# Probabilities of the first self-attention handled by four heads at a time in place of two, and the query's rounding written in other passes

### Which function is being tuned?

```python
def _fq_sym(x, axis):
    s = jnp.max(jnp.abs(x), axis=axis, keepdims=True) / 127.0
    s = jnp.maximum(s, 1e-08)
    q = jnp.clip(jnp.round(x / s), -127.0, 127.0) * s
    return x + jax.lax.stop_gradient(q - x)

def _fq_unsigned(x, axis):
    s = jnp.max(x, axis=axis, keepdims=True) / 255.0
    s = jnp.maximum(s, 1e-08)
    q = jnp.clip(jnp.round(x / s), 0.0, 255.0) * s
    return x + jax.lax.stop_gradient(q - x)
...
q = (x @ Wq + bq).reshape(1, B * N, H, hd)
kv = (cond @ Wkv + bkv).reshape(1, -1, 2, H, hd)
...
q = _fq_sym(q * scale, axis=-1); k = _fq_sym(k, axis=-1); v = _fq_sym(v, axis=2)
attn = jnp.einsum('bhqd,bhkd->bhqk', q, k)
attn = jax.nn.softmax(attn.astype(jnp.float32), axis=-1)
attn = _fq_unsigned(attn, axis=-1)
out = jnp.einsum('bhqk,bhkd->bqhd', attn, v)
return out @ Wp + bp
```

### Which lines change?

`HQ` is the number of groups of four heads in a tile. Scores, maxima and exponentials stay in groups of two heads; rounding, transposition, the copy out of PSUM and weighing go by four. The buffers of the exponentials, the rounded and the transposed probabilities double in size (still two of each), and a PSUM buffer of transposed probabilities is filled fully where it was filled by half. Exponentials go on where the rounding of two groups earlier is done. The loops of TensorE, ScalarE and VectorE are ordered anew. The queries' scale is made by two small passes in place of four, and the rounding of the queries (scale, add and subtract a large constant, clip) is put into three passes in another way: a two-input pass multiplies by SCALE and the reciprocal, a second two-input pass clips above and adds the constant, which it now reads from a tile, and the pass that writes BF16 subtracts it and clips below.

```diff
--- before.py
+++ after.py
@@ -339,6 +339,7 @@
 
     EPS = 1e-5
     HG = HEADS1 // 2
+    HQ = HG // 2
     QH = HEADS1 // 2
     SCALE = 1.0 / HD1 ** 0.5
     ROUND = 1536.0
@@ -374,18 +375,18 @@
         xT_hi, xT_lo = m.sb("xT_hi", [P, KB, P], F32R), m.sb("xT_lo", [P, KB, P], F32R)
         q_f = m.sb("q_f", [P, D])
         q_am, q_r = m.sb("q_am", [P, HEADS1]), m.sb("q_r", [P, HEADS1])
-        q_t = m.sb("q_t", [P, HEADS1])
+        magic = m.sb("magic", [P, 1])
         q_s = [m.sb(f"q_s{i}", [P, HEADS1]) for i in range(2)]
         q_rep = m.sb("q_rep", [P, HEADS1, 3, HD1], BF16)
         qT = [m.sb(f"qT{i}", [P, HEADS1, P], BF16) for i in range(2)]
         nmax = m.sb("nmax", [P, HEADS1])
         mx = m.sb("mx", [P, HEADS1])
         den, rden = [m.sb(f"den{i}", [P, HEADS1]) for i in range(2)], m.sb("rden", [P, HEADS1])
-        e_f = m.sb("e_f", [P, 2, 2, KEYS])
-        p_q = m.sb("p_q", [P, 2, 2, KEYS], FP16)
+        e_f = m.sb("e_f", [P, 2, 4, KEYS])
+        p_q = m.sb("p_q", [P, 2, 4, KEYS], FP16)
         ident_h = m.sb("ident_h", [P, P], FP16)
         level, minus = m.sb("level", [P, 1]), m.sb("minus", [P, P], BF16)
-        pT = m.sb("pT", [P, 2, 2, 2, P], BF16)
+        pT = m.sb("pT", [P, 2, 4, 2, P], BF16)
         o_f = m.sb("o_f", [P, D])
         oT_hi, oT_lo = m.sb("oT_hi", [P, KB, P], F32R), m.sb("oT_lo", [P, KB, P], F32R)
         y = m.sb("y", [P, D])
@@ -395,7 +396,7 @@
         qT_ps = m.ps("qT_ps", [P, QH, P], BF16)
         y_ps = m.ps("y_ps", [P, D])
         s_ps = [m.ps(f"s_ps{i}", [P, 2, KEYS]) for i in range(2)]
-        pT_ps = [m.ps(f"pT_ps{i}", [P, 2, 2, 2 * P], FP16) for i in range(2)]
+        pT_ps = [m.ps(f"pT_ps{i}", [P, 4, 2, P], FP16) for i in range(2)]
         o_ps = m.ps("o_ps", [P, D])
         ident_ready, xT_split, x_added = m.sem("ident_ready"), m.sem("xT_split"), m.sem("x_added")
         mw_hi, mw_ready = m.sem("mw_hi"), m.sem("mw_ready")
@@ -544,15 +545,15 @@
                                             start=True, stop=True)
                 last.then_inc(scored, 1)
 
-            def transpose_p(t, g):
+            def transpose_p(t, c):
                 if not exists(t):
                     return
-                v = t * HG + g
+                v = t * HQ + c
                 pe.wait_ge(rounded, v + 1)
                 wait(pe, pT_ready, v - 1)
-                for i in range(2):
+                for i in range(4):
                     for kt in range(2):
-                        last = nc.tensor.transpose(pT_ps[g % 2][:, i, kt, 0:P], p_q[:, g % 2, i, kt * P:(kt + 1) * P],
+                        last = nc.tensor.transpose(pT_ps[c % 2][:, i, kt, :], p_q[:, c % 2, i, kt * P:(kt + 1) * P],
                                                    ident_h[:, :])
                 last.then_inc(pT_done, 1)
 
@@ -561,19 +562,19 @@
                 for kt in range(2):
                     nc.tensor.matmul(o_ps[:, :], minus[:, :], v_int[:, kt, :], start=(kt == 0), stop=False)
 
-            def weigh(t, g):
+            def weigh(t, c):
                 if not exists(t):
                     return
-                v = t * HG + g
+                v = t * HQ + c
                 pe.wait_ge(pT_ready, v + 1)
-                if g == 0:
+                if c == 0:
                     sum_values(t)
-                for i in range(2):
-                    h = 2 * g + i
+                for i in range(4):
+                    h = 4 * c + i
                     for kt in range(2):
-                        last = nc.tensor.matmul(o_ps[:, h * HD1:(h + 1) * HD1], pT[:, g % 2, i, kt, :],
+                        last = nc.tensor.matmul(o_ps[:, h * HD1:(h + 1) * HD1], pT[:, c % 2, i, kt, :],
                                                 v_int[:, kt, h * HD1:(h + 1) * HD1], start=False,
-                                                stop=(g == HG - 1 and i == 1 and kt == 1))
+                                                stop=(c == HQ - 1 and i == 3 and kt == 1))
                 last.then_inc(pv_done, 1)
 
             def transpose_o(t):
@@ -599,41 +600,33 @@
 
             pe.wait_ge(ident_ready, 9)
             for n in range(TILES + 4):
-                transpose_p(n - 4, 6)
                 score(n - 3, 2)
-                transpose_p(n - 4, 7)
+                transpose_p(n - 4, 3)
                 project(n - 1, (1,))
                 score(n - 3, 3)
-                weigh(n - 4, 5)
+                weigh(n - 4, 2)
+                weigh(n - 4, 3)
                 transpose_p(n - 3, 0)
-                weigh(n - 4, 6)
-                weigh(n - 4, 7)
-                transpose_p(n - 3, 1)
                 score(n - 3, 4)
                 transpose_o(n - 4)
                 score(n - 3, 5)
                 project(n - 1, (2,))
-                transpose_p(n - 3, 2)
+                score(n - 3, 6)
+                transpose_p(n - 3, 1)
                 weigh(n - 3, 0)
-                score(n - 3, 6)
-                transpose_p(n - 3, 3)
-                weigh(n - 3, 1)
                 project_out(n - 4, (0,))
                 transpose_q(n - 2, 0)
                 score(n - 3, 7)
                 project(n - 1, (3,))
-                weigh(n - 3, 2)
-                weigh(n - 3, 3)
+                weigh(n - 3, 1)
                 project_out(n - 4, (1,))
-                transpose_p(n - 3, 4)
                 project_out(n - 4, (2,))
                 score(n - 2, 0)
-                transpose_p(n - 3, 5)
+                transpose_p(n - 3, 2)
                 transpose_q(n - 2, 1)
                 score(n - 2, 1)
                 project(n, (0,))
                 project_out(n - 4, (3,))
-                weigh(n - 3, 4)
 
         @block.scalar
         def _(act):
@@ -652,22 +645,22 @@
                 if g == 0:
                     wait(act, rden_ready, t - 1)
                 act.wait_ge(nmax_ready, v + 1)
-                wait(act, rounded, v - 1)
+                wait(act, rounded, v // 2 - 1)
                 for i in range(2):
                     h = 2 * g + i
-                    last = nc.scalar.activation(e_f[:, g % 2, i, :], s_ps[g % 2][:, i, :], ACT.Exp,
+                    last = nc.scalar.activation(e_f[:, g // 2 % 2, h % 4, :], s_ps[g % 2][:, i, :], ACT.Exp,
                                                 bias=nmax[:, h:h + 1], scale=q_s[par][:, h:h + 1],
                                                 accum_out=den[par][:, h:h + 1])
                 last.then_inc(exped, 1)
 
-            def copy_p(t, g):
+            def copy_p(t, c):
                 if not exists(t):
                     return
-                v = t * HG + g
+                v = t * HQ + c
                 act.wait_ge(pT_done, v + 1)
                 wait(act, pv_done, v - 1)
-                nc.scalar.activation(pT[:, g % 2, :, :, :].rearrange("p i k c -> p (i k) c"),
-                                     pT_ps[g % 2][:, :, :, 0:P].rearrange("p i k c -> p (i k) c"), ACT.Relu,
+                nc.scalar.activation(pT[:, c % 2, :, :, :].rearrange("p i k c -> p (i k c)"),
+                                     pT_ps[c % 2][:, :, :, :].rearrange("p i k c -> p (i k c)"), ACT.Relu,
                                      bias=level[:, 0:1], scale=-1.0).then_inc(pT_ready, 1)
 
             def copy_o(t):
@@ -682,23 +675,19 @@
                 nc.scalar.copy(w[0][:, k, :], src[:, k, :]).then_inc(mw_hi, 1)
             for n in range(TILES + 2):
                 exponentials(n - 1, 1)
-                copy_p(n - 2, 6)
-                copy_p(n - 2, 7)
+                copy_p(n - 2, 3)
                 copy_q(n - 1, 1)
                 exponentials(n - 1, 2)
                 exponentials(n - 1, 3)
+                copy_o(n - 2)
                 copy_p(n - 1, 0)
-                copy_o(n - 2)
+                exponentials(n - 1, 4)
+                exponentials(n - 1, 5)
                 copy_p(n - 1, 1)
-                exponentials(n - 1, 4)
-                copy_p(n - 1, 2)
-                exponentials(n - 1, 5)
-                copy_p(n - 1, 3)
                 copy_q(n, 0)
                 exponentials(n - 1, 6)
                 exponentials(n - 1, 7)
-                copy_p(n - 1, 4)
-                copy_p(n - 1, 5)
+                copy_p(n - 1, 2)
                 exponentials(n, 0)
             R.normalise(act, 0)
 
@@ -719,29 +708,28 @@
             def scale_q(t):
                 if not exists(t):
                     return
-                head.settle()
-                head(nc.vector.tensor_scalar(q_t[:, :], q_am[:, :], SCALE / 127.0, 1e-8, ALU.mult, ALU.max))
                 wait(dve, exped, (t - 1) * HG)
                 head.settle()
-                head(nc.vector.tensor_scalar(q_s[t % 2][:, :], q_t[:, :], 1.0, None, ALU.mult))
-                head(nc.vector.reciprocal(q_r[:, :], q_t[:, :]))
+                head(nc.vector.tensor_scalar(q_s[t % 2][:, :], q_am[:, :], SCALE / 127.0, 1e-8, ALU.mult, ALU.max))
                 head.settle()
```

(33 more changed lines are left out.)

### What does the profiler show before the change?

One profiled execution on the slowest core, in us unless ns is written; L12 is line 12 of the kernel. 1 busy time (PEld: TensorE's weight loads), 2 busy tenths in 40 slices (PEclk: granted clock), 3 DMA queues, 4 the chain that ended last, 5 costly groups with the idle time before them and its releaser, 6 DMA issues. The chain is left out here.

```text
span 2731.2 us, 45259 instructions
## 1 busy us (share of the span) xinstructions
PE 2466.7 (90%) x15672; PEld 2094.4 (77%) x15672; DVE 1888.8 (69%) x3146; ACT 1557.5 (57%) x3854; POOL 1099.4 (40%) x1106
## 2 busy tenths in 40 slices
PE   6888812999999999999999979996999899999998
PEld 4566511898898988888888858875999678888887
DVE  5999876888888887677766679775999622121223
ACT  3999965777777777676766644233777612121211
POOL 3233152666666665555555500342443311111111
PEclk7999855999999999999999989998999999999999
DMA  4211237445454544343333124434321131312112
GB/s 166 111 47 48 92 97 260 159 158 172 153 168 155 167 146 155 107 127 111 100 102 109 61 88 153 113 104 148 100 79 41 50 127 62 108 63 107 62 62 93
DMA packets 210290, 309.47 MB, mean 113 GB/s; under 512 B 46897, under 2 KB 137649, under 8 KB 201521
## 3 DMA queue, kind: packets, MB, share of 16 engines
q1 hardware_dynamic: 210064, 306.59, 34.5%
HBM read 236.09 MB, written 70.45 MB: 112 GB/s over the span
## 5 line engine op out<-in xcount | busy, mean ns | idle before, releaser
L2805 POOL TENSOR_TENSOR s_a_r<-s_a_f,s_a_r 128x512 fp32r<-128x512 f32 x64 | 82.6, 1290 | 453.5 <-ACT s_a_r L2887 453.5
L1462 PE MATMUL at_pq_ps<-pa_w_hi,pa_xq 128*128 128x512 f32 x512 | 211.9, 414 | 33.7 <-POOL at_k_sq L1753 31.8
L1631 ACT ACTIVATE ro_x<-at_s_ps,at_nmax 128x256 f32<-128x256 f32 x512 | 237.1, 489 | 5.2 <-DVE at_nmax L1820 5.2
L2975 DVE TENSOR_TENSOR s_a_f<-s_g_s,s_u_ps 128x512 f32<-128x512 f32 x64 | 44.0, 687 | 278.4 <-PE s_u_ps L2839 256.4
L1641 ACT CAST at_pT_hi<-at_pT_ps 128x1024 fp32r<-128x1024 f32 x128 | 130.2, 1017 | 177.0 <-PE at_pT_ps L1545 177.0
L1706 POOL TENSOR_TENSOR at_q_rs<-at_q_var,at_half 128x4 f32<-128x4 f32 x128 | 129.0, 1008 | 240.3 <-DVE at_q_var L1776 240.3
L1820 DVE TENSOR_REDUCE at_nmax<-at_s_ps 128x4 f32<-128x1024 f32 x128 | 156.7, 1224 | 79.0 <-PE at_s_ps L1528 73.4
L1713 POOL TENSOR_TENSOR at_k_rs<-at_k_var,at_half 128x2 f32<-128x2 f32 x128 | 146.1, 1142 | 143.3 <-DVE at_k_var L1783 143.2
L1462 PE MATMUL at_pq_ps<-pa_w_lo,pa_xq 128*128 128x512 f32 x512 | 201.0, 392 | 0.0
L2826 PE MATMUL s_g_ps<-ff_xT,s_w 128*128 128x512 f32 x768 | 188.8, 396 | 9.0 <-DVE s_w L2898 5.5
L2839 PE MATMUL s_u_ps<-ff_xT,s_w 128*128 128x512 f32 x768 | 185.9, 391 | 0.2 <-DVE s_w L2898 0.2
(11 more groups left out here) (298 smaller groups left out, 7843.2 us busy)
## 6 DMA issues: line engine op xcount, KB each, us to landing
pa_xkv<-xs SPq DMA_DIRECT2D x64, 1024.0 KB, 5.0
pa_xq<-xs SPq DMA_DIRECT2D x64, 512.0 KB, 3.9
ff_xT<-xnT SPq DMA_DIRECT2D x32, 1024.0 KB, 6.9
cat<-at_cat SPq DMA_DIRECT2D x128, 128.0 KB, 1.9
sh_raw<-cat SPq DMA_DIRECT2D x64, 256.0 KB, 2.9
xs<-qi_xo SPq DMA_DIRECT2D x48, 256.0 KB, 2.9
x<-s_y SPq DMA_DIRECT2D x32, 256.0 KB, 2.0
sh_raw<-in_wproj SPq DMA_DIRECT2D x32, 256.0 KB, 3.1
```

Source lines behind the costliest of these rows:

```text
L1462: last = nc.tensor.matmul(pq_ps[j][:, :], xq[d % NX][:, k, tok], w[:, par, k, 0:QC], start=(k == 0 and y == 0), stop=(k == KB - 1 and y == 1))
L1631: last = nc.scalar.activation(e[u][:, i, :], s_ps[:, i, :], ACT.Exp, bias=nmax[u][:, i:i + 1], accum_out=den[u][:, i:i + 1])
```

### How long did it take before?

| | |
|---|---|
| time, median of 3 | 2729.81 us (2728.42 to 2734.99) |
| time of the profiled execution | 2733.19 us |
| its span | 2731.2 us |
| TensorE busy, share of the span | 2466.7 us, 90% |
| VectorE busy | 1888.8 us, 69% |
| ScalarE busy | 1557.5 us, 57% |
| GpSimd busy | 1099.4 us, 40% |
| mean granted TensorE clock | 0.948 |

### Faster or slower?

Slower: a run takes 1.7% more time than it did.

| | median | runs | lowest to highest |
|---|---|---|---|
| before | 2731.12 us | 4 | 2728.42 to 2734.99 |
| after | 2778.89 us | 4 | 2778.42 to 2779.26 |

The ratio is 1.0171, 95% interval 1.0159 to 1.0183: the change makes the kernel slower by 1.7%, 47.8 us. The span of the profiled execution grew from 2731.2 to 2776.9 us, and its mean granted TensorE clock fell from 0.948 to 0.931.

A forecast was written before the change was run, and what follows sets the result against it. ScalarE was to become the tighter engine: 14.9 us of work plus a gap of about 1.1 gives 15.9 to 16.0 us a tile, 0.75 less, times sixteen 12 us. Predicted 2718 us, range 2704 to 2730.

The forecast's parts named there:

- the price of the wide passes: First self-attention: a ScalarE copy of 1024 elements takes 1.15 us, a VectorE rounding 0.7; ScalarE saves 0.7 a tile.
- a tile of 16.7 us: Starting point in the first self-attention's loop: 96 probability copies in 200 us, eight a tile, so 16.7 us a tile.
- its present gap of 1.1 us a tile should stay or grow a little: ScalarE's idle time per tile of the first self-attention stays near 1.1 us, giving a tile of 15.9 to 16.0 us.
- ScalarE's work, put at 14.9 us a tile: ScalarE in the loop: four copies of 1024 replace eight of 512, work falling from 15.6 to 14.9 us a tile.
- as a two-input pass it should cost 0.68 like its neighbour: VectorE's rounding of the queries, 1.375 us while waiting for GpSimd, falls to 0.68, saving 0.7 us.
- VectorE's work falls to 14.7 us: VectorE in the loop: wider roundings, the query pass and two fewer tiny passes save 1.4 of 16.1 us a tile.
- 0.4 without a row for it: VectorE's query scale: two tiny passes fewer give another 0.4 us a tile.
- The other side that was named: Coarser groups stall ScalarE 0.5 us in each of four groups, delay maxima: tile 17.3 us, 2740 us; slower 0.10.

### Why was the prediction wrong?

**The main cause.** After the change TensorE has nothing to do for 1.55 us while it waits for the fifth group's exponentials, and does behind that wait what it used to do in it: transpositions of probabilities (eight in place of four), the two wide matmuls that start the weighing, and the first weighing. The query transpositions that ScalarE needs next come later by all of this. With these waits the granted clock of the loop falls from 0.89 to 0.74, which is half clock (1.2 GHz) for about half of the time, some 10.5 us of each 20.5 us tile in place of some 3.5 of 17.07 (twice the missing share times the tile), and the late chain runs in just that part. It takes 4.8 us at 1.2 GHz, ScalarE waits up to 2.3 us and VectorE up to 2.4 us for it, and that delays the work which TensorE waits for next. (That the clock was below 1.00 before the change cost nothing as far as shown: with only the query passes exchanged in the kernel before, tiles were 17.0 us in stretches at clock 1.00 and at 0.90.) With matmuls that nobody reads put into TensorE's waits, and order and data left alone, the clock was 1.00, the tile fell from 20.50 to 17.93 us and the time from 2778.9 to 2744.9 us. With the two wide matmuls alone moved up into the wait it was 2748.5 us. So the clock carries 2.57 of the 3.43 us that a tile grew, and 34 of the 47.8 us. This is in line with the Trainium skill, "TensorE: Matmul & The Clock Gate", section "What's actually happening", by which the engine is throttled unless its activity keeps the throttle off; the granted clock in the windows shows it here.

**Right: the price of the wide passes.** A copy of 1024 elements was put at 1.15 us and took 1.12; a rounding of 1024 at 0.7 and took 0.686. The saving was put too high: 0.7 us of ScalarE's work a tile was counted, and 0.25 came. The forecast also started from a tile of 16.7 us, counted from the copies in 200 us; the trace has 17.07 from one tile to the next. That error is small and bears alike on both sides of the comparison.

The windows from 140 to 300 us, first before, then after, give the work of each engine in a tile, as busy time over 160 us times the tile:

```profile
140.00:300.00 160.00, 139.40 (x1167) 96.34 (x1168) 154.07 (x384) 150.47 (x405) 51.01 (x48) 0.89 0.14 44
```

```profile
140.00:300.00 160.00, 132.10 (x970) 95.46 (x977) 130.99 (x274) 123.35 (x304) 40.26 (x38) 0.74 0.13 38
```

**Wrong, and decisive: the step "its present gap of 1.1 us a tile should stay or grow a little".** The forecast took ScalarE's work, put at 14.9 us a tile, and added the time that it stood idle before. ScalarE's work did fall, from 16.05 to 15.8 us a tile, but its gap went from 1.0 to 4.7 us. The gap was not a property of ScalarE: it was what the order on TensorE left, and the change rewrote that order. Work of TensorE, which is 87% busy and was held not to be the limit, was moved out of a wait to behind it. The forecast looked at TensorE's sum of work, which did not change, and neither at its place nor at the clock at which it would run.

**Wrong: the step "as a two-input pass it should cost 0.68 like its neighbour".** The neighbour costs 0.68 because it starts 0.03 us before GpSimd's addition (226.36 against 226.39 us in the kernel before); in the one tile of the kernel after where it started 0.16 us behind it (309.99 us), it took 1.65. The two-input pass that starts beneath that addition took 1.64 us, longer than the 1.375 of the pass it replaced; with GpSimd's addition cut to one column it took 0.692. The Trainium skill, "SBUF — State Buffer", section "Who interferes with whom", says that a VectorE instruction with two SBUF inputs contends with a GpSimd instruction that reads SBUF, and that issue order decides which of the two has to wait; by that rule the forecast saving of 0.7 us is none, and the trace agrees. The query passes alone, in the kernel before, gave 2734.5 us against 2734.0: two small passes fewer and a longer wait nearly cancel.

**Wrong: VectorE's work falls to 14.7 us.** It went from 16.4 us a tile to 16.8 (the third busy time in the same windows). Besides the query pass, the rounding passes had filled a wait. In VectorE's timeline before, with a rounding between a maximum and its scaling:

```profile
228.37 0.68 DVE L754 TENSOR_REDUCE s_mx<-s_s_ps 128x2 f32<-128x512 f32 x1
228.97 0.41 DVE L820 TENSOR_SCALAR s_p_q<-s_e_f 128x512 f16<-128x512 f32 x1
229.31 0.15 DVE L763 TENSOR_TENSOR s_nmax<-s_mx,s_q_s 128x2 f32<-128x2 f32 x1
229.38 0.68 DVE L754 TENSOR_REDUCE s_mx<-s_s_ps 128x2 f32<-128x512 f32 x1
```

and after, without it:

```profile
189.14 0.68 DVE L742 TENSOR_REDUCE s_mx<-s_s_ps 128x2 f32<-128x512 f32 x1
189.92 0.16 DVE L751 TENSOR_TENSOR s_nmax<-s_mx,s_q_s 128x2 f32<-128x2 f32 x1
190.00 0.69 DVE L742 TENSOR_REDUCE s_mx<-s_s_ps 128x2 f32<-128x512 f32 x1
```

From one maximum to the next it is 1.01 us with the rounding and 0.86 without: taking the pass out saves 0.15 us, as the scaling can't start before 0.78 us behind its maximum, where an independent pass starts after 0.60. The wide rounding occupies 0.60 us start to start, the narrow one 0.34, so four pairs give back 4 x 0.15 = 0.6 us and the four others pay 4 x 0.26 = 1.0. The second query pass adds 0.27 (1.64 against 1.375). In VectorE's timelines the passes that make the queries' scale take 0.45 us up to the start of the next pass (202.10 to 202.55 after) in place of 0.74 (238.34 to 239.08 before), so 0.29 came back where the forecast had put 0.4 without a row for it. Together that is 0.4 more.

**The other side that was named** (coarser groups lengthen the chain, 17.3 us a tile, 2740 us) had the direction and a fifth of the size: it reckoned 0.5 us of waiting in four places and did not name the clock. With TensorE kept busy, at full clock, the tile was 17.93 us. What is left there, 0.86 us, lies between the exponentials of the third and the fifth group (4.27 us before, 5.35 with the clock at 1.00), where VectorE's passes are the chain: with GpSimd's addition cut to one column as well, that stretch fell to 4.41 us and the kernel to 2732.4 us. The changed kernel with the query passes of before, at the low clock, took 5.07 us for that stretch and 2774.0 us in all, in place of 5.33 and 2778.9: the longer pass is about a quarter of what the stretch grew, and the rest lies with the order and the width of VectorE's other passes, which no run took apart.

**The order alone makes over half of the loss.** The kernel before, with groups of two and only the seventh group's scores put ahead of a transposition and of the start of the weighing, took 2759.1 us, 27.6 more than the 2731.6 of before at that time. There the clock is a smaller part: tiles of 18.0 us at clock 1.00 alternate with tiles of 19.5 at 0.82, against 17.07 before. How much of the rest belongs to groups of four heads stays open.

### What carries over to other kernels?

When a pipeline is ordered anew, find for each wait of the in-order TensorE what it did in that wait before and does now, and follow what the other engines need from behind it: two wide matmuls moved from behind a wait into it were worth 30 of 48 us here. An engine's gap is not a constant to be added to its work, and a small pass that stands between two dependent ones can fill a wait, so that removing it saves little (0.15 us here, where the pass occupies 0.34 elsewhere). Before a pass is exchanged for another form to get it from under a GpSimd instruction, look which of the two starts first: both forms waited here.

### What did the runs show of the hardware that was not expected?

- The same loop can settle at a low clock by itself: 0.74 from 140 to 300 us with the changed order, 0.90 to 1.00 with two matmuls moved, 1.00 with idle matmuls added. A wait of 2.37 us in a tile at clock 1.00 did not lower it.
- A clock of 0.90 in place of 1.00 cost nothing (tiles of 17.6 and 17.7 us with the two matmuls moved; 17.0 and 17.0 in the kernel before with the new query passes) where it fell on work with slack.
- A VectorE pass that starts beneath a GpSimd addition ended after it: 0.3 us after for the pass with constants (0.43 us where nothing holds it), 0.55 us after for the one with two inputs (0.69 where nothing holds it).
